# A vision tower on one core: bulk transfers cut in pieces and tied to the count of score units, and the expert's weights asked for at the head of their stage

### Which function is being tuned?

```
h = concat(cls_tok, cls, patches @ W.T + b)                    # (8, 3138, 128)
q, k, v = split(layernorm(h) @ Wqkv.T + bqkv)                  # 8 heads of 16
q, k = rope(q), rope(k)
h = h + (softmax(q @ k.T * 16**-0.5) @ v) @ Wproj.T + bproj
x = layernorm(h)
scores = softmax(mean(x, axis=1) @ Wg + bg)                    # 16 experts
e = argmax(scores)                                             # one expert for an image
h = h + scores[e] * (x @ We[e] + be[e])
```

### Which lines change?

Transfers of whole tensors are cut in four (H, V and the output by tiles or heads, the Q and K parts by columns), with the counts of their semaphores raised to match. Inside the loop a new helper, `paced`, puts a wait for `scores` ahead of each piece: it may be issued when unit u of head g is done, and u rises by two (PACE) from piece to piece. The loads of a head are not cut; its fifteen transfers are paced from unit 0 to 26, the last not. The denominators are paced from unit 28, pixels wait for unit 30, the stores from 54, the attention's twelve pieces from 72 (so to unit 94, which is unit 16 of the next head), the output from 70. `load_expert` goes from behind the load of the next head to the first place of head 7. Ahead of the loop and behind it nothing is paced.

```diff
+PACE = 2
+QUARTERS = [(0, 7), (7, 13), (13, 19), (19, NT)]
+QSPAN = [(x, y) for x, y in ((0, 785), (785, 1570), (1570, 2354), (2354, N))]
...
+            def paced(g, u):
+                if g is not None:
+                    wait_apart(sp, scores, UPH * g + u + 2, passed)
...
-            def store_h(a):
-                sp.wait_ge(a_drained, NA * a + NG)
-                sp.dma_start(h_s[a], H[:]).then_inc(h_stored, 16)
+            def store_h(a, g=None, u=0):
+                wait_apart(sp, a_drained, NA * a + NG, passed)
+                for i, (t0, t1) in enumerate(QUARTERS):
+                    paced(g, u + PACE * i)
+                    sp.dma_start(h_s[a, :, t0:t1, :], H[:, t0:t1, :]).then_inc(h_stored, 16)
...
+                    for i, (x, y) in enumerate(QSPAN):
+                        paced(g, u + PACE * (4 * p + i))
+                        sp.dma_start(qk_s[a, side, p, :, x:y], PARTS[:, p, x:y]).then_inc(qk_stored, 16)
...
-            def load_head(a, head, par):
+            def load_head(a, head, par, g=None):
...
+                        paced(g, PACE * (7 * n + 2 * i))
                         sp.dma_start(QA[par][to, 0:N], qk_s[a, 0, Q_PARTS[i], comps, :]).then_inc(qk_in[par], 16)
+                        paced(g, PACE * (7 * n + 2 * i + 1))
                         sp.dma_start(KA[par][to, :], qk_s[a, 1, K_PARTS[i], comps, :]).then_inc(qk_in[par], 16)
...
-            def load_attention(c):
-                load_sums(c, 0, NUM, num_in)
-                sp.dma_start(H[:], h_s[c]).then_inc(h_in, 16)
+            def load_attention(c, g=None, u=0):
+                load_sums(c, 0, NUM, num_in, g, u)
+                for i, (t0, t1) in enumerate(QUARTERS):
+                    paced(g, u + PACE * (8 + i))
+                    sp.dma_start(H[:, t0:t1, :], h_s[c, :, t0:t1, :]).then_inc(h_in, 16)
...
+                    if h == 7:
+                        with sp.If(b > 0):
+                            load_expert(b)
                     if h < HEADS - 1:
                         wait_apart(sp, scores, UPH * g + 1, passed)
                         wait_apart(sp, v_staged, g + 1, passed)
-                        load_head(b, h + 1, (h + 1) % 2)
+                        load_head(b, h + 1, (h + 1) % 2, g)
...
-                            load_den(previous(b), b)
+                            load_den(previous(b), b, g, 28)
...
-                    if h == 7:
-                        with sp.If(b > 0):
-                            load_expert(b)
                     store_o(g, 0)
...
-                            load_attention(previous(b))
+                            load_attention(previous(b), g, 72)
...
-                            store_out(previous(b), b)
+                            store_out(previous(b), b, g, 70)
```

More of the change, by code:

```diff
@@ L326, in _, with store_v, store_parts @@
             needed = sp.value_load(flag[0:1, 0:1], min_val=0, max_val=1)
-            def store_h(a):
-                sp.wait_ge(a_drained, NA * a + NG)
-                sp.dma_start(h_s[a], H[:]).then_inc(h_stored, 16)
[L333 to L338, removed]
+            def paced(g, u):
[6 more added lines that the diff above has]
+                    sp.dma_start(h_s[a, :, t0:t1, :], H[:, t0:t1, :]).then_inc(h_stored, 16)
+            def store_v(a, g=None, u=0):
+                wait_apart(sp, a_drained, NA * a + 3 * NG, passed)
+                for i in range(4):
+                    paced(g, u + PACE * i)
+                    sp.dma_start(v_s[a, :, 2 * i:2 * i + 2, :, :], V[:, 2 * i:2 * i + 2, :, :]).then_inc(v_stored, 16)
+            def store_parts(a, side, g=None, u=0):
+                wait_apart(sp, parts_ready, 2 * a + side + 1, passed)
                 for p in range(PARTS_):
-                    sp.dma_start(qk_s[a, side, p], PARTS[:, p, :]).then_inc(qk_stored, 16)
+                    for i, (x, y) in enumerate(QSPAN):
+                        paced(g, u + PACE * (4 * p + i))
+                        sp.dma_start(qk_s[a, side, p, :, x:y], PARTS[:, p, x:y]).then_inc(qk_stored, 16)
             def rows(a, head, side, p):
@@ L361, in find_maxima @@
                 wait_apart(sp, m_stored, 32 * HEADS * a + 32 * HEADS + 32, passed)
-            def load_head(a, head, par):
-                for base in (0, TILE):
+            def load_head(a, head, par, g=None):
+                comps = slice(head * HD, (head + 1) * HD)
+                for n, base in enumerate((0, TILE)):
                     for i, at in enumerate(ROWS_AT):
                         to = slice(base + at, base + at + HD)
-                        comps = slice(head * HD, (head + 1) * HD)
+                        paced(g, PACE * (7 * n + 2 * i))
                         sp.dma_start(QA[par][to, 0:N], qk_s[a, 0, Q_PARTS[i], comps, :]).then_inc(qk_in[par], 16)
+                        paced(g, PACE * (7 * n + 2 * i + 1))
                         sp.dma_start(KA[par][to, :], qk_s[a, 1, K_PARTS[i], comps, :]).then_inc(qk_in[par], 16)
+                    paced(g, PACE * (7 * n + 6))
                     sp.dma_start(QA[par][base + SHIFT_AT:base + SHIFT_AT + SHIFT_ROWS, 0:N],
@@ L383, in load_sums, with load_den @@
                         w = min(J_WIDTHS[j], N - q)
+                        paced(g, u + PACE * (4 * half + j))
                         sp.dma_start(tile[:, q:q + w],
                                      o_img[c, :, j, i, :, JW * half:JW * half + w]).then_inc(arrived, 16)
-            def load_den(c, turn):
+            def load_den(c, turn, g=None, u=0):
                 for half in range(2):
                     wait_apart(sp, o_stored[half], 16 * HEADS * turn + 16, passed)
-                load_sums(c, 1, DEN, den_in)
-            def load_attention(c):
-                load_sums(c, 0, NUM, num_in)
-                sp.dma_start(H[:], h_s[c]).then_inc(h_in, 16)
+                load_sums(c, 1, DEN, den_in, g, u)
+            def load_attention(c, g=None, u=0):
[3 more added lines that the diff above has]
+                    sp.dma_start(H[:, t0:t1, :], h_s[c, :, t0:t1, :]).then_inc(h_in, 16)
             def load_expert(turn):
@@ L401, in load_expert, with store_out @@
                 sp.dma_start(BS[:], io["b_expert"][ds(e, 1)]).then_inc(expert_in, 16)
[L403 to L406, removed]
+            def store_out(c, turn, g=None, u=0):
+                wait_apart(sp, c_drained, NCP * turn + NCP, passed)
+                for i, (t0, t1) in enumerate(QUARTERS):
+                    t1 = min(t1, NT - 1)
+                    paced(g, u + PACE * i)
+                    sp.dma_start(out[c, P * t0:P * t1, :].rearrange("(t p) c -> p t c", p=P),
+                                 H1[:, t0:t1, :]).then_inc(out_stored, 16)
                 sp.dma_start(out[c, P * (NT - 1):N, :], H1[0:LAST, NT - 1, :]).then_inc(out_stored, 16)
@@ L698, in attention_job @@
                 nc.vector.tensor_tensor(NUM[:], NUM[:], DEN[:], ALU.mult).then_inc(attn_ready, 1)
-                dve.wait_ge(h_in, 16 * turn + 16)
+                dve.wait_ge(h_in, 16 * NQT * (turn + 1))
                 cc.link(nc.vector.tensor_tensor(H[:], H[:], BP[:, None, :].to_broadcast([P, NT, C]), ALU.add), turn, apart=True)
```

46 lines of the change are left out of this document (24 added, 22 removed).

### What did one profiled run look like?

One profiled execution on the slowest core, in us unless ns is written; L12 is line 12 of the kernel. 1 busy time (PEld: TensorE's weight loads), 2 busy tenths in 40 slices (PEclk: granted clock), 3 DMA queues, 4 the chain that ended last, 5 costly groups with the idle time before them and its releaser, 6 DMA issues.

```text
span 5361.3 us, 117031 instructions
## 1 busy us (share of the span) xinstructions
PE 4789.7 (89%) x42756; PEld 2345.9 (44%) x42756; DVE 1300.6 (24%) x2985; ACT 4602.3 (86%) x5018; POOL 42.5 (1%) x76
## 2 busy tenths in 40 slices
PE   3799899989899899998999989999889989899894
PEld 2344344434444444444444444444444434444442
DVE  6104001332113221152212411123211322001025
ACT  0789899989899898998989988899889989799892
POOL 0000000000000000000000000000000000000000
PEclk7899999999999999999999999999999999899996
DMA  3523432352343432343342442433332351332312
GB/s 105 94 38 71 75 44 54 59 118 33 58 70 69 88 51 51 59 82 74 52 69 51 77 90 37 77 58 100 50 57 52 59 118 27 57 58 36 63 28 63
DMA packets 107739, 344.68 MB, mean 64 GB/s; under 512 B 18637, under 2 KB 86680, under 8 KB 86680
## 3 DMA queue, kind: packets, MB, share of 16 engines
q1 hardware_dynamic: 107184, 336.81, 34.9%
HBM read 218.87 MB, written 117.87 MB: 63 GB/s over the span
## 4 chain that ended last, share of the span: by engine, by line
PE 64%; ACT 19%; issue 9%; DMA 3%; DVE 3%; SPq 1%; ACTq 1%; DVEq 0%
PE PO L954 30%; PE S L931 26%; ACT E L519 19%; PE PO L852 2%; DMA BS<-in_b_expert 2%; PE PO L845 1%; PE PO L890 1%; PE PO L840 1%; PE PO L869 1%; PE PO L843 1%; PE PO L876 1%; DVE DX L693 0%; DMA QA<-shift_scratch 0%; ACTq L517 0%; DMA qk_scratch<-PARTS 0%
## 5 line engine op out<-in xcount | busy, mean ns | idle before, releaser
L519 ACT ACTIVATE E<-S 128x1008 f32<-128x1008 f32 x4992 | 4596.2, 1043 | 647.5 <-PE S L931 599.9
L954 PE MATMUL PO<-E,VX 128*32 128x393 f32 (+4 forms) x27136 | 2542.3, 492 | 23.8 <-ACT E L519 13.7
L931 PE MATMUL S<-QA,KA 50*128 50x504 f32 (+28 forms) x13120 | 2013.5, 394 | 342.1 <-issue 148.6
L931 PEld LDWEIGHTS S<-QA,KA 50*128 50x128 f32 x13120 | 1248.2, 188 | 1290.8 <-ACT E L519 826.4
L954 PEld LDWEIGHTS PO<-E,VX 128*32 128x32 f32 x27136 | 773.9, 110 | 1113.6 <-issue 531.9
L755 DVE COPY OB<-PO 128x393 f32<-128x393 f32 x128 | 72.8, 569 | 1369.3 <-PE PO L954 1369.3
L852 PE MATMUL PO<-XNT,WQK 128*128 128x224 f32 x448 | 149.9, 425 | 37.5 <-DVE QB L643 36.9
L643 DVE TENSOR_SCALAR QB<-PO,BQK 128x448 f32<-128x448 f32 (+1 forms) x112 | 76.7, 685 | 355.4 <-PE PO L852 345.9
L693 DVE RECIPROCAL DX<-DX 128x3138 f32<-128x3138 f32 x8 | 158.1, 19765 | 15.0 <-DMA DX<-o_scratch 15.0
L716 DVE TENSOR_TENSOR VRES<-PO,H 128x512 f32<-128x512 f32 (+1 forms) x56 | 35.4, 632 | 479.7 <-PE PO L869 479.7
L852 PEld LDWEIGHTS PO<-XNT,WQK 128*128 128x128 f32 x448 | 73.3, 201 | 143.9 <-issue 96.7
(11 more groups left out here) (80 smaller groups left out, 1167.5 us busy)
## 6 DMA issues: line engine op xcount, KB each, us to landing
QA<-qk_scratch SPq DMA_DIRECT2D x384, 196.1 KB
KA<-qk_scratch SPq DMA_DIRECT2D x384, 196.1 KB
qk_scratch<-PARTS SPq DMA_DIRECT2D x32, 1569.0 KB, 7.0
o_scratch<-OB SPq DMA_DIRECT2D x128, 196.5 KB, 1.9
h_scratch<-H SPq DMA_DIRECT2D x8, 1600.0 KB, 5.3
v_scratch<-VRES SPq DMA_DIRECT2D x8, 1600.0 KB, 5.2
VH<-v_scratch SPq DMA_DIRECT2D x64, 200.0 KB, 17.9
H<-h_scratch SPq DMA_DIRECT2D x8, 1600.0 KB, 15.4
```

Source lines behind the costliest of these rows:

```text
L519: nc.scalar.activation(E[:, at:at + UW].rearrange("p (n w) -> p n w", w=BW), S[u % SLOTS][:, :, 0:BW], ACT.Exp, scale=SCALE).then_inc(prob ...
L931: last = nc.tensor.matmul(S[u % SLOTS][0:r, n, at:at + w], KA[par][rows_, kt * P:kt * P + r].bitcast(F32R), QA[par][rows_, q0:q0 + w].bitc ...
L954: last = nc.tensor.matmul(PO[half][32 * j:32 * j + 32, to:to + c1 - c0], VX[par][0:r, kt, :], E[0:r, c0 % EW:c0 % EW + c1 - c0], start=kt ...
```

### How long did it take before?

| | |
|---|---|
| median of three runs | 5363.62 us |
| profiled execution | 5363.15 us |
| its span, first to last instruction | 5361.3 us |
| TensorE busy (matmuls) | 4789.7 us, 89% of the span |
| ScalarE busy | 4602.3 us, 86% |
| VectorE busy | 1300.6 us, 24% |
| mean granted clock of TensorE | 0.945 |
| q1, bulk transfers | 336.81 MB, 34.9% of sixteen engines |
| q8, instructions | 405 packets, 6.64 MB, 0.6% |

### What was predicted before the run?

Bound: TensorE stops, and ScalarE with it, when instruction fetches wait behind bulk loads, or for the expert's bias. Terms 96 + 91 + 0 + 59 + 11 - 3 = 254 us off 5363 gave 5109 us; range 5070 to 5205.

### Faster or slower?

Change in run time: -4.3%.

The changed kernel took 5128.43 us, the median of four runs (5127.17 to 5130.49), against 5364.42 for the kernel before on the same chip: a ratio of 0.9566, 95% interval 0.955 to 0.9583. The profiled execution took 5128.83 us with a span of 5127.0, so the two profiled executions differ by 234.3 us. Forecast were 5109 us and 254 us off.

A forecast was written before the change was run, and what follows sets the result against it.

The forecast's parts named there:

- jump in head 5: TensorE's jump over unused maxima code in head 5: loss falls from 16.8 to 5.4 us per image, saving 91 us.
- behind the jump: The 19 units after the jump in head 5: their 2.4 us loss left in place, 0 saved, 19 at best.
- turn of the loop: Passage from one image to the next: 6.4 us falls to 4.6 in six images, saving 11 us.
- more and smaller transfers: Extra pieces at the kernel's start and end: one more landing's worth, 3 us lost; none and 10 the ends.
- Paced loads of heads: Head loads, one transfer in two units: fetch waits 2 to 5 us; heads 0, 1, 2 save 33, 37, 26 us.
- What is pushed back: Loads starting late in heads 5 and 7 remain bursts: 1 us charged per head 7, 6 us; at worst 28.
- The expert's weights: Head 7, expert requested first into an empty queue: TensorE's bias wait goes in six images, saving 65 us, less 6.
- The output store in four pieces: End of each image: last piece issued at unit 76 lands before the loop turns, saving 11 us over six images.
- Rival 1: Instruction fetches wait until q1 is empty; heads 0 to 2 and turn keep their loss, jump half: 5259 us; chance 0.08.
- Rival 2: Stops in heads 0 to 2 have another cause than late fetches and stay: 5205 us; chance 0.06.
- Rival 3: Head 5: attention transfers come too late, H 4.5 us late in seven images: 5141 us; chance 0.04.
- Rival 4: Slower: busier q1 makes fetches late in every head's first 28 units, 4.6 us each: 5403 us; chance 0.03.

### Why the prediction came out as it did

The mechanism was right and the sum close; several of its terms were not. Loss taken away, over the run (the measured column is the difference of the same stretches, summed over the images, by the method of rows 5, 9 and 11):

| term | predicted, us | measured, us |
|---|---|---|
| head 0 | 33 | 32 |
| head 1 | 37 | 43 |
| head 2 | 26 | 25 |
| jump in head 5 | 91 | 83 |
| behind the jump | 0 | 22 |
| expert, less the late fetch in head 7 | 65 - 6 | 62 - 36 |
| turn of the loop | 11 | 3 |
| more and smaller transfers | -3 | -3 |
| the rest | 0 | 3 |
| sum | 254 | 234 |

**Paced loads of heads: held, 100 us for 96.** The estimate that some 5 us of a fetch are hidden was enough, as head loads paced at two units leave no stop in these stretches. Head 1 gave more than its term, since the stretch in rows 9 (17.54 us) is one of the shortest of the eight, 17.52 to 19.29. One sign named for it was off: q1 was to be near 90% in a head load. A window of it in head 0 (2610 to 2630) has less, with packets of q8 among them:

```profile
q1 hardware_dynamic: 446, 2.11, 70.6%
q8 instruction: 2, 0.03, 1.1%
```

By bytes it is as forecast: 2.11 MB in 20 us are 92% of the rate of the burst at the jump (1.37 MB in 11.9 us). The packets take less time for the same bytes.

**The jump: held, 6.4 us left each instead of 5.4.** The reason for its size (SP is held, at most one piece is in flight) is what the queues show above, and it holds in seven images, with 6.0 us left each. The first image was overlooked: it has no attention load, so the paced load of head 6 is in flight at its jump, the stop is 7.55 us and 9.5 us are left.

**Behind the jump: mis-sized, 22 us instead of 0.** I left the 2.4 us where they were and put "19 at best" as their bound, from one image alone. Before, four of the eight images have a second stop in this stretch (2.56 to 4.26 us), and in the fifth the granted clock was 0.92; after, no image has that stop, and in the fifth the clock is 1.00, though the DMA engines are at 105%. A fetch does fall into this burst. From 2998 to 3003, in the fifth image:

```profile
q1 hardware_dynamic: 115, 0.70, 105.5%
q8 instruction: 1, 0.02, 2.1%
```

The packet comes at 3000.65, 4.7 us behind the first transfer of the load, and TensorE does not stop for it; it is the same in the other six images (3.3 to 5.8 us). Why it is in time here, and late in head 7, is not shown.

**What is pushed back: the step that failed most, 36 us instead of 6.** The prediction saw that head 7's load would still be a burst and charged 1 us a head, "at worst 4.6". It was 6.0 in each of six images (36.0 by the kernel that begins this load later), beyond the bound. The time line:

```profile
3140.94 0.31 SPq L423 DMA_DIRECT2D BS<-in_b_expert  x1
...
3142.19 0.34 SPq L385 DMA_DIRECT2D QA<-qk_scratch  x1
...
3149.26 0.38 PE L911 MATMUL PO<-gate,ones 1*128 1x1 f32 x2
...
3151.53 0.49 SPq L391 DMA_DIRECT2D VH<-v_scratch  x1
...
3163.95 2.41 PE L980 MATMUL PO<-E,VX 128*32 128x391 f32 x10 [3.27 <-issue]
```

The bias comes in time: TensorE goes through the gate at 3149.26 without a wait. But SP issues the next image's whole load in 9.3 us, and from 3147 to 3160 q1 has

```profile
q1 hardware_dynamic: 253, 1.59, 103.7%
```

and q8 nothing; its packet comes in the next 2.5 us and TensorE goes on at 3163.95. The stop is 3.27 us, and the stretch 5.65 longer than the 13.08 of the undisturbed one: the rest goes with the lower clock of the stretch (0.91), whose matmuls take 14.95 us instead of 12.55. The bound of 4.6 was the loss of one other stretch, that of head 1, and so no bound at all for a stop behind another burst. The experiment with the expert first alone shows the same on the kernel before: what is freed from one wait meets the next fetch behind the same burst.

**The expert's weights: held for the wait** (62 of 65 us), since the request into an empty queue comes in time, and the last image alone keeps a wait of 3.7 us.

**The output store in four pieces: failed, 3 us instead of 11.** "The last is issued at unit 76 and lands before the turn" counted only the pace, not the wait for the drained output ahead of it, which ends about there; the pieces go in a row.

**More and smaller transfers: 2.7 us at the two ends, where 3 were forecast**, and not the 36 of pieces added one behind another. With starts that scatter by 2 us, 2.7 can't be told from nothing.

**The rivals.** Rival 1, that a fetch waits until q1 is empty, fell: in the paced loads packets of q8 pass beside a q1 of 70.6%. It fell in the kernel before already. The prediction says of both of its fetches that they came only near the end of the load; that is so in head 0, but at the jump q1 was as busy in the six us behind the packet of rows 4. From 3119 to 3125:

```profile
q1 hardware_dynamic: 138, 0.75, 98.0%
```

Rival 2, another cause in heads 0 to 2, fell: they move with the pace of the head loads alone. Rival 3 did not come: VectorE waits longer for H (70.0 us in all), but in each of the seven images it is done eight us ahead of the first projection. Rival 4 fell: heads 3, 4 and 6 shortened by 0.9, 0.1 and 0.9 us over the run.

The misses on one side (30 us in head 7, 8 at the turn, 8 at the jump, 5 in heads 0 and 2 and the expert) are largely covered by behind the jump (22) and head 1 (6): some of the closeness of 5109 to 5128 is luck.

The Trainium skill's page "Runtime: NRT & Kernel Launch", section Instruction fetch mechanics, says that crossing a block of instructions is mostly hidden while a taken branch out of the window forces a fetch. The traces agree on the branch (3.02 us with an empty q1, 4.04 with a piece of H under way, 15.41 behind a whole load), and on straight code beside paced loads, where head 0's stretch takes 15.44 us without a stop; stops of 2.26 and 3.27 us stood behind bursts. The page "DMA: Bandwidth & Descriptors" of the Trainium skill, section Queues, rings and completion order, says that each DMA engine takes its queues in turn and leaves one only after a whole packet. The rows fit a turn that comes late, with 13 us of q1 alone; how much one such packet held, no run shows.

What stays open is pacing without the expert first: with the request still behind a load that waits for units of the same head, TensorE would wait at the gate for a bias that SP can't yet ask for, and this was not tried. Loads of heads cut in smaller pieces without a pace were not tried either.

### What carries over to other kernels?

A wait for "issue" on an engine that has work, beside a bulk queue at 100% and no packet in the instruction queue, was a late instruction fetch here, and the cure is on the engine that issues transfers: hand them out more slowly than they drain, and cut what is too large to be paced. Whatever delays a paced list (a wait for routing, for a drained output) makes a burst of what was due in the meantime, so begin the count behind that wait: one number did that here and took the time from 0.957 to 0.950 of before. A move that takes a wait away is worth what the next late thing leaves of it, so look for the fetch behind it.

### What did the runs show of the hardware?

- The pace has an edge: with transfers of 1.7 us issued every 1.86 us the time is 0.957 of that before, every 0.93 us 0.990.
- A jump with an empty bulk queue stops TensorE for 3.0 to 3.5 us, behind a whole load of a head for 14.4 to 15.9.
- A stop costs more than it lasts: 3.27 us in head 7 were 5.65 of time, with the granted clock of the stretch at 0.91 and not 1.00.
- With H in one transfer of 1.6 MB, which lands in 12.4 us at the median, and the next load begun in the stop, the jump's stretch is 2.2 us longer than with four paced pieces, in the mean of seven images (16.0 against 13.8), and the stretch behind it 4.3 (22.3 against 18.0).
